# ScalarE's two steps in a slot, rounding and activation, change places

**Profile.** The page is one execution under the profiler, slowest core; times in us unless marked ns, Lnnn a source line. Parts: engine busy times, 40 slices in busy tenths (PEclk is TensorE's granted clock), DMA queues, the critical chain, the costliest instruction groups (busy, mean ns, idle before and its releaser), DMA issues.

```text
span 601.7 us, 11178 instructions
## 1 busy us (share of the span) xinstructions
PE 491.6 (82%) x3912; PEld 463.1 (77%) x3912; DVE 362.9 (60%) x1050; ACT 274.8 (46%) x625; POOL 268.4 (45%) x289
## 2 busy tenths in 40 slices
PE   2487887978568897978798877788899989989993
PEld 2386776967468786877788767778799989989992
DVE  6556564547442655577486576977876678455441
ACT  3233315243536675566445744356445544343331
POOL 0515224022228486453275746964374227423331
PEclk9688795958669998999799899999999999999997
DMA  7210200010160000000002006001000000000000
GB/s 283 75 69 27 87 4 22 26 61 8 36 245 2 1 2 1 2 1 1 2 1 66 33 2 193 2 0 51 2 15 1 3 1 8 9 1 2 16 2 15
DMA packets 10929, 20.68 MB, mean 34 GB/s; under 512 B 4184, under 2 KB 5592, under 8 KB 10752
## 3 DMA queue, kind: packets, MB, share of 16 engines
q1 hardware_dynamic: 10880, 20.06, 10.1%
HBM read 19.14 MB, written 0.91 MB: 33 GB/s over the span
## 4 chain that ended last, share of the span: by engine, by line
PE 31%; issue 14%; POOL 9%; ACT 9%; DVE 8%; POOLq 0%; ACTq 0%; DVEq 0%
PE banks L232 13%; POOL zl L1302 6%; PE banks L1800 2%; ACT xn L368 2%; PE banks L1885 2%; PE banks L1899 2%; PE banks L1903 1%; PE banks L1904 1%; PE banks L1900 1%; PE banks L1901 1%; ACT zh L1433 1%; DVE zg L1690 1%; DVE nbias L359 1%; ACT zbuf L1425 1%; POOL wn L1285 1%
## 5 line engine op out<-in xcount | busy, mean ns | idle before, releaser
L1302 POOL TENSOR_TENSOR zl<-zg,zh 128x296 fp32r<-128x296 f32 x136 | 113.2, 833 | 193.6 <-ACT zh L1433 193.5
L1433 ACT ACTIVATE zh<-zg 128x296 fp32r<-128x296 f32 x136 | 60.4, 444 | 43.6 <-DVE zg L1690 43.3
L1678 DVE TENSOR_TENSOR zg<-zbuf,banks 128x296 f32<-128x296 f32 x72 | 33.2, 461 | 50.7 <-PE banks L232 27.7
L1428 ACT ACTIVATE zbuf<-banks 128x296 f32<-128x296 f32 x72 | 29.9, 415 | 68.0 <-PE banks L232 67.7
L1885 PE MATMUL banks<-gT,sel 128*128 128x296 f32 x136 | 45.1, 332 | 14.2 <-ACT zbuf L1425 11.6
L1425 ACT ACTIVATE zbuf<-banks,pack 128x296 f32<-128x296 f32 x64 | 32.4, 506 | 49.6 <-PE banks L232 49.3
L1690 DVE TENSOR_TENSOR zg<-zbuf,banks 128x296 f32<-128x296 f32 x64 | 29.3, 458 | 38.8 <-PE banks L1885 38.2
L363 POOL TENSOR_TENSOR rstd<-rstd,mhalf 74x4 f32<-74x4 f32 x16 | 16.1, 1009 | 75.8 <-DVE rstd L354 75.6
L232 PE MATMUL banks<-xh,gate_up_high 128*128 128x296 f32 x144 | 43.7, 303 | 2.7 <-DVE zg L1690 2.6
L1690 DVE TENSOR_TENSOR zg<-zg,banks 128x296 f32<-128x296 f32 x72 | 32.9, 457 | 18.2 <-PE banks L1885 17.6
L232 PE MATMUL banks<-xr,gate_up_low 128*128 128x296 f32 x144 | 43.4, 301 | 0.0
(11 more groups left out here) (273 smaller groups left out, 1676.4 us busy)
## 6 DMA issues: line engine op xcount, KB each, us to landing
gate_up_low_raw<-in_w_ffn SPq DMA_DIRECT2D x9, 512.0 KB, 4.6
xs<-in_patches SPq DMA_DIRECT2D x4, 888.0 KB, 4.6
wstage<-in_w_ffn SPq DMA_DIRECT2D x8, 384.0 KB, 3.2
mid_raw<-in_w_att SPq DMA_DIRECT2D x1, 1152.0 KB, 5.1
down_low_raw<-in_w_ffn SPq DMA_DIRECT2D x9, 128.0 KB, 4.5
out<-h SPq DMA_DIRECT2D x4, 222.0 KB
sel_raw<-in_sel SPq DMA_DIRECT2D x1, 832.0 KB, 6.7
pack<-in_pack SPq DMA_DIRECT2D x1, 593.5 KB, 5.8
```

Of the source, the lines that this page charges most:

```text
L1302: pool.tensor_tensor(zl[:, s % RING1], zg[:, s % RING1], zh[:, s % RING1].bitcast(F32), ALU.subtract).then_inc(low_done, 1)
L1428: act.activation(zbuf[:, s % 2], gate_bank(s), ACT.Silu).then_inc(activated, 1)
L1433: act.activation(zh[:, s % RING1], zg[:, s % RING1], ACT.Copy).then_inc(high_done, 1)
L1678: dve.tensor_tensor(zg[:, s % RING1], zbuf[:, s % 2], banks[:, UP, 0:NT], ALU.mult).then_inc(times_up_done, 1)
```

**Starting point.**

- time, median of 3 runs: 608.28 us (605.4 to 609.65)
- profiled execution, its own time: 603.45 us
- its span in the trace: 601.7 us
- mean granted TensorE clock: 0.906
- busy: TensorE matmul, VectorE, ScalarE, GpSimd: 82%, 60%, 46%, 45%
- chain that ended last: TensorE 31%, issue 14%, GpSimd 9%, ScalarE 9%, VectorE 8%

**Reference program.**

```python
# first mixture, every expert computed for every token, 8 experts x 256
z = gelu(einsum("bsh,ehd->bsed", x, down_w) + down_b)
moe = einsum("bseh,bse->bsh", einsum("bsed,edh->bseh", z, up_w), sparse)   # top-2 gates
# second mixture, 8 experts x 192 and a shared one of 768
g = silu(einsum("bsd,edh->bseh", x, w_gate)); u = einsum("bsd,edh->bseh", x, w_up)
out = dense_g-weighted sum of (g * u) @ w_down, mixed with the shared expert
```

**Modification.** In each slot ScalarE does `product_high(s - 1)` first and `activation_of(w, t)` second. Nothing else is touched.

```diff
                     if t == A["copy"] and w:
                         mixture_copies(w - 1)
-                    activation_of(w, t)
                     if s:
                         product_high(s - 1)
+                    activation_of(w, t)
                     if w + 1 < NC:
                         gates_of(t, w + 1, GATES0)
```

**Estimate beforehand.** The prediction gave TensorE most of the work in both expert stages, with slots tied by a ring over TensorE, VectorE and ScalarE. It summed 608.3 + 10 + 10 - 3 = 625 us, 8 times in 10 between 609 and 643.

**Effect.** The kernel now needs 3.4% more time.

| | before | after |
|---|---|---|
| time, median | 606.84 us (4 runs, 603.53 to 609.65) | 627.38 us (4 runs, 626.43 to 628.37) |
| ratio, 95% interval | | 1.0341 (1.028 to 1.0401): slower |
| profiled execution, its span | 603.45 us, 601.7 us | 628.37 us, 626.6 us |
| mean granted TensorE clock | 0.906 | 0.889 |
| first mixture, from its first gate spread to that of the second | 185.59 us | 192.73 us |

The change costs about 20 us. The two spans differ by 24.9 us, more than the medians do, because the profiled execution was the fastest of the kernel before and the slowest of the kernel after. Of the 24.9 us, 2.3 us lie ahead of the first slot, where nothing was changed; the first mixture has 7.1 us of it, the second 15.5 us, the tail nothing.

A forecast was written before the change was run, and what follows sets the result against it.

The forecast's parts named there:

- ring over three engines: Both expert stages: TensorE spreads gates, VectorE multiplies, ScalarE rounds, and its activation must end before TensorE's next spread; no size.
- Tight slots of the first mixture: First expert stage: activation 0.3 us later, so 1.6 us slots grow about 0.3 us; half of 64 slots, 10 us.
- Full slots of the second mixture: Second expert stage: rounding and activation delay VectorE's next product where it is full; 25 of 72 slots at 0.4 us, 10 us.
- Lateness of VectorE as an extra of "some us": Rounding's 32 waits for VectorE, 43.3 us, now also delay activation and gate spread; may add some us on top.
- The gain: GpSimd's low part starts earlier, so TensorE's 6.5 us of waits for it may shrink by about 3 us.
- 10 + 10 - 3: Loss of 10 us in each expert stage, less 3 us of shorter TensorE waits for GpSimd's low part.

**Why the prediction was right in the sum and not in all its terms.**

**The main cause.** The kernel works through its hidden features in 136 slots. In each of them ScalarE applies the activation, TensorE spreads the token gates, VectorE multiplies by them, and ScalarE rounds the product. ScalarE runs its queue in order, so putting the rounding of slot s-1 ahead of the activation of slot s ties the activation to VectorE's product of s-1, and TensorE's gate spread waits for the activation. With that wait put in alone, ScalarE's order left as it was, the kernel took 619.93 us beside 605.74 us (ratio 1.0227, where the whole change has 1.0341). With the old order back in just the 48 slots where VectorE's product had come after the start of the activation, the ratio fell to 1.0082. So waiting for VectorE is about two thirds of the loss, and the rest is what the rounding adds by standing between VectorE's product and the activation. The prediction had this ring over three engines, the direction and the sum: 625 us forecast, 627.38 us measured.

**Tight slots of the first mixture: mis-sized.** "such a slot of 1.6 us grows by about 0.3. If half of the 64 slots are as tight, that is 10 us" was too much on both counts. 22 slots of that mixture took under 1.95 us before. Of these 17 grew by at most 0.28 us, 2.3 us in all. The other five grew by 0.49 to 1.46 us, 3.9 us in all; in three of them the next slot is one of the 48 late ones. Even where a slot had been at its shortest the 0.3 us was seldom met: of the nine that took 1.58 or 1.59 us, four grew by 0.15 or 0.16 us, two by 0.26 and 0.28 us, three by more. In a slot of 1.77 us the activation had started 1.12 us after the spread ahead of it and now started 1.29 us after it, so that it grew by 0.15 us. The mixture still lost 7.1 us, 4.0 of them in its last window (the last block of tokens), where attention work on VectorE makes the product late.

**Full slots of the second mixture: the place was right, the size too small.** It was put at 25 slots of 0.4 us, 10 us. From trace to trace 16 of its slots grew by over 0.4 us, 18.9 us together, seven gave back 4.5 us, most of the others stayed within 0.1 us, and the mixture lost 15.5 us. Its last window, where TensorE binds, lost nothing (38.0 us in both), as forecast.

**Lateness of VectorE as an extra of "some us": here the step failed.** The prediction counted the 32 waits of the rounding for VectorE and gave them no size, as if they came on top. Late slots are the body of the loss: putting the old order back in the 48 of them returned three quarters of it. Why a late slot costs so much follows from what each step waits for: before, TensorE only needed the product to start the hidden matmuls of slot s+1; after, it needs product, rounding (about 0.4 us) and activation (0.4 to 0.5 us) before it can spread the gates of slot s, one step earlier in its queue.

**Not in the sum: the function table.** In 7 slots ScalarE has to load the activation's table again. Where VectorE is late in such a slot, the load (1.28 us) used to run meanwhile; now it stands behind the rounding. A one-element activation of the same function ahead of the rounding in those 7 slots gave 622.73 us, some 4 to 5 us less than the change as it was made. Part of that came by the clock: the granted clock of the second mixture was 0.99 in that kernel, as before the change, and 0.96 with the change as it was made.

**Not in the sum: the clock.** After a wait of 3.20 us for the activation TensorE's granted clock was 0.50 for the next 5 us. With that wait filled by unused matmuls, or cut to 1.76 us by moving the table load, the clock stayed at 1.00 and the time to the next spread was 2.59 us in place of 4.70 us. With six more waits filled in the same way the whole kernel took 626.30 us and the second mixture still ran at 0.97, so what the clock costs in total stays open.

**The gain: right.** "may shrink by about 3 us": TensorE's wait for GpSimd's low part went from 6.5 to 3.6 us. With the activation's wait put in alone, where the rounding comes no earlier, it was 5.8 us, so the earlier rounding is what shortened it.

So 10 + 10 - 3 hit a loss of which about 2 us come from tight slots and most from late ones, table load and lower clock included. That the sum came so close is luck: two errors of opposite sign cancelled.

**What to carry to other kernels.**

An engine that works in order passes every wait on to all that stands behind it: before two steps of a queue change places, look at when the inputs of each come in the slots where the producer is late, not in a quiet slot. A step whose result another engine needs next should not stand behind one whose result is needed two slots later. A function-table load belongs with the first work of its function, so a wait put ahead of that work delays the load too.

**What the runs showed of the hardware.**

A table load on ScalarE took 1.28 us and the next activation began 0.02 us after it (506.70 + 1.28 = 507.98, activation at 508.00). The Trainium skill, in "ScalarE: Activation LUTs", section "What ACT_TABLE_LOAD costs", gives about 1283 ns for the load, with which this trace agrees, and about 1380 ns of draining besides; no such gap shows here between the load and its activation, nor in the 0.01 us between the end of the rounding at 506.69 and the start of the load.

The load does not start ahead of a semaphore wait that belongs to its activation: with that wait added to the kernel before and the order left as it was, ScalarE idled 1.91 us and began the load at 501.94, 0.07 us after the end of VectorE's product at 501.87.
